# Attention gathers that leave out rows outside the unit's node tile, with shorter fills between them

**Profiler page.** How to read it: one execution, slowest core, us unless ns; L and a number is a source line. 1 busy time by engine, 2 the same in 40 slices (tenths; PEclk the granted TensorE clock), 3 DMA queues, 4 the chain that set the end, 5 groups by cost and what they waited for, 6 DMA issues and landing times. The chain is left out here.

```text
span 5204.6 us, 84805 instructions
## 1 busy us (share of the span) xinstructions
PE 3806.3 (73%) x17590; PEld 3000.8 (58%) x17591; DVE 3647.9 (70%) x9882; ACT 2135.1 (41%) x5069; POOL 3941.8 (76%) x4715
## 2 busy tenths in 40 slices
PE   1696777777777778888685777777777677777759
PEld 0344555555555567787443555555555466766646
DVE  3696888888888856566474888888888844444458
ACT  0113555555555523333113555555555423333322
POOL 2217888888888647777787888888888558888857
PEclk9897999999999989999896999999999978888879
DMA  3356677677676456667676777776777466666658
GB/s 111 115 201 200 202 202 204 202 201 202 197 203 201 136 132 138 134 132 142 116 156 176 203 203 203 202 204 199 201 201 203 119 135 125 124 127 134 131 140 233
DMA packets 664320, 883.44 MB, mean 170 GB/s; under 512 B 126257, under 2 KB 492269, under 8 KB 664013
## 3 DMA queue, kind: packets, MB, share of 16 engines
q0 software_dynamic: 261248, 529.64, 42.9%
q1 hardware_dynamic: 369907, 322.55, 20.7%
q10 hardware_dynamic: 32860, 28.05, 1.9%
HBM read 749.33 MB, written 130.59 MB: 169 GB/s over the span
## 5 line engine op out<-in xcount | busy, mean ns | idle before, releaser
L859 POOL DMA_INDIRECT kv<-kv_scratch,src_u x1760 | 1690.2, 960 | 327.6 <-POOL spacer L839 209.0
L1130 PE MATMUL sum_p<-msg,hot_s 128*128 128x273 f32 x3520 | 1082.6, 456 | 713.1 <-issue 476.8
L1318 POOL DMA_INDIRECT sum_scratch<-ysum,dest x700 | 1100.2, 1572 | 283.7 <-issue 160.9
L1130 PEld LDWEIGHTS sum_p<-msg,hot_s 128*128 128x128 f32 x3520 | 713.8, 213 | 994.7 <-issue 659.7
L1118 PE MATMUL qe<-sums,hot_q 128*128 x3520 | 898.6, 401 | 74.2 <-ACT hot_q L890 48.0
L1118 PEld LDWEIGHTS qe<-sums,hot_q 128*128 128x128 f32 x3520 | 713.1, 206 | 215.5 <-issue 84.5
L996 DVE SCALAR_TENSOR_TENSOR sums<-sums,keep,sum_p 128x273 f32 x880 | 434.0, 493 | 439.2 <-PE sum_p L1130 429.9
L899 ACT ACTIVATE hot_s<-iota_f,ndrel_u 128x128 f32<-128x128 f32 x1760 | 559.6, 391 | 334.8 <-PE sum_p L1130 334.7
L970 DVE TENSOR_TENSOR prod<-qe,kv 128x1024 f32<-128x1024 f32 x440 | 535.7, 1217 | 69.0 <-DMA kv<-kv_scratch,src_u 57.6
L839 POOL MEMSET spacer<- 128x384 bf16 x1320 | 574.1, 435 | 1.6 <-issue 0.7
L985 DVE TENSOR_TENSOR msg<-kv,turned 128x1024 f32<-128x1024 f32 x440 | 532.8, 1211 | 6.7 <-PE sum_p L1130 6.2
(11 more groups left out here) (247 smaller groups left out, 5240.0 us busy)
## 6 DMA issues: line engine op xcount, KB each, us to landing
drow<-drel_scratch SPq DMA_DIRECT2D x220, 256.0 KB
ea<-in_edge_attr SPq DMA_DIRECT2D x100, 512.0 KB, 5.1
srow<-in_src_rows SPq DMA_DIRECT2D x100, 512.0 KB, 5.3
kv<-kv_scratch,src_u POOLq DMA_INDIRECT x1760, 3.7
kv_scratch<-res SPq DMA_DIRECT2D x100, 256.0 KB, 2.1
hin<-h_scratch SPq DMA_DIRECT2D x154, 128.0 KB
h_scratch<-res SPq DMA_DIRECT2D x150, 128.0 KB, 2.5
masks<-mask_scratch SPq DMA_DIRECT2D x110, 128.2 KB
```

The source lines that it names most:

```text
L859: g.indirect_dma_start(out=kv[:, slot, :], out_offset=None, in_=KVd, in_offset=bass.IndirectOffsetOnAxis(ap=src_u[:, par, u:u + 1], axis=0 ...
L1130: ins = pe.matmul(sum_p[i][:, 0:XW], hot_s[:, q % 2, 2 * i + u, :], msg[:, q % 2, 2 * i + u, :], start=(u == 0), stop=(u == 1))
L1318: g.indirect_dma_start(out=sum_d[r], out_offset=bass.IndirectOffsetOnAxis(ap=dest[:, k, j:j + 1], axis=0), in_=ysum[:, k, j, :], in_offset ...
```

**Timings so far.**

| what | value |
| --- | --- |
| time, median of 3 runs | 5204.15 us (5203.32 to 5222.0) |
| profiled execution, its own time | 5206.33 us |
| its span in the profile | 5204.6 us |
| GpSimd busy | 3941.8 us (76%) |
| TensorE busy | 3806.3 us (73%) |
| VectorE busy | 3647.9 us (70%) |
| ScalarE busy | 2135.1 us (41%) |
| GpSimd's queue of DMA | 529.64 MB, 42.9% of 16 engines |
| moved over the whole span | 883.44 MB, mean 170 GB/s |

**Task.**

```python
q = (xn @ wq[l] + bq[l]).reshape(n, H, DH)      # n = 6250, H = 8, DH = 32
k = (xn @ wk[l] + bk[l]).reshape(n, H, DH)
v = (xn @ wv[l] + bv[l]).reshape(n, H, DH)
scores = jnp.einsum('ehd,ehd->eh', q[dst], k[src]) * scale
m = jax.ops.segment_max(scores, dst, num_segments=n)
ex = jnp.exp(scores - m[dst])
z = jax.ops.segment_sum(ex, dst, num_segments=n)
attn = ex / z[dst]
agg = jax.ops.segment_sum(attn[:, :, None] * v[src], dst, num_segments=n)
```

**Patch.** In the setup, a row of the source table whose edge isn't of the unit's node tile gets 8192 added to its node number, except in the first 48 units (the ring's first filling). The gathers get a bound of 6911, and leave out rows above it; the ring's slot then keeps what an earlier unit left there. The scratch tile that GpSimd fills after three of four gathers has 128 columns in place of 384.

```diff
+FAR = 1 << 13
+assert FAR >= NPA
...
+                    v.tensor_scalar(out=later[:, :], in0=unit_no[:, :], scalar1=float(RING * UB), scalar2=float(FAR),
+                                    op0=ALU.is_ge, op1=ALU.mult).then_inc(later_s, 1)
...
-                    v.tensor_copy(srow_f[:, :, :], srow[:, :, :]).then_inc(srcf_done, 1)
...
+                    v.wait_ge(later_s, 1)
+                    v.scalar_tensor_tensor(out=skip[:, :, :], in0=valid[:, :, :], scalar=0.0,
+                                           in1=later[:, :].unsqueeze(2).to_broadcast([P, IC, P]),
+                                           op0=ALU.is_equal, op1=ALU.mult).then_inc(skip_s, 1)
+                    v.wait_ge(skip_s, 1)
+                    v.scalar_tensor_tensor(out=srow_f[:, :, :], in0=srow[:, :, :], scalar=0.0, in1=skip[:, :, :],
+                                           op0=ALU.add, op1=ALU.add).then_inc(srcf_done, 1)
...
-                spacer = sb(ph, "spacer", [P, 3 * P], bf16)
+                spacer = sb(ph, "spacer", [P, P], bf16)
...
-                                        in_offset=bass.IndirectOffsetOnAxis(ap=src_u[:, par, u:u + 1], axis=0)
-                                    ).then_inc(ring_in[par * GB + j], 16)
+                                        in_offset=bass.IndirectOffsetOnAxis(ap=src_u[:, par, u:u + 1], axis=0),
+                                        bounds_check=NPA - 1, oob_is_err=False).then_inc(ring_in[par * GB + j], 16)
```

More of the change, by code:

```diff
@@ L167, in gnn_kernel @@
             ge0 = sb(ph, "ge0", [P, IC, P])
+            skip = sb(ph, "skip", [P, IC, P])
+            later = sb(ph, "later", [P, IC])
             valid = sb(ph, "valid", [P, IC, P])
@@ L177, in gnn_kernel @@
             drel_done, key_done, srcf_done, tr_done, tr_out, stored, nt_stored, nt_in, dve_c, zeroed, z_out_s, grp, nt_zero = s.many(13)
-            drel_b_done = s.one()
+            drel_b_done, later_s, skip_s = s.many(3)
             with nc.Block() as block:
```

**Outcome.** The edit saved 3.6% of the run time.

| | before | after |
| --- | --- | --- |
| time, median of 4 runs | 5203.73 us (5198.11 to 5222.0) | 5021.95 us (5014.4 to 5032.28) |
| span of the profiled execution | 5204.6 us | 5016.7 us |
| GpSimd busy | 3941.8 us | 3751.3 us |
| bytes on GpSimd's DMA queue | 529.64 MB | 480.06 MB |

The ratio is 0.9643, with a 95% interval of 0.9622 to 0.9664: 182 us less.

The account below looks back on a forecast made before the run. GpSimd's instruction stream was taken to bound both attention stages: 0.58 us less a quad over 440 quads is 255 us, less some 25 us for stage starts and ends and 2 us for setup, giving 4975 us, range 4895 to 5215 us.

Parts of the forecast that it names:

- GpSimd sets the pace: Both attention stages: GpSimd's gathers and fills follow without real wait, 6.09 us a quad; VectorE next at 5.05 us.
- The fill at 0.21 us: GpSimd's fill in attention: 128 columns take 0.21 us, saving 0.225 us on each of 1320 fills, 297 us.
- The gather with a bound costs the same: GpSimd's gathers in attention: with a bound still 0.96 us each, which no profile row showed.
- The forecast's way to a slower kernel: Gathers: comparing rows with the bound adds time; 0.17 us cancels the gain, 0.25 us gives 5350 us; slower 0.17.
- Something comes back by VectorE and at the ends of the stages: Attention: VectorE and TensorE waits make the quad 5.5, not 5.42 us; stage starts and ends take some 25 us.
- The 2 us for the longer setup: Setup, where rows to leave out are marked: 2 us taken off the gain.
- Fewer bytes bring nothing: Gathers' DMA: at 0.70 of its time and 201 GB/s not the limit, so leaving out rows alone brings nothing.
- The rival reading: Attention gathers, theory B of the experiments: short fill pays only with fewer rows, alone 5020 us or more; no chance given.

**Why the prediction was right, with three terms off.**

**What the change did.** Each attention stage is paced by GpSimd's stream of instructions: gathers of 128 rows of keys and values, a fill of a scratch tile behind three of four of them, and a copy behind the fourth. Four gathers with what stands between are a quad. Shortening the 1320 fills from 384 to 128 columns took 281.9 us from it, and the bound on the 1760 gathers put 97.8 us back (0.960 to 1.016 us for one). The difference is 184 us; the time fell by 182 us, from 5203.73 to 5021.95 us. The rows left out brought nothing. Forecast were 4975 us in a range of 4895 to 5215 us: right in the direction, the cause and the range, and 47 us too low. That it came so close is partly luck, since three of its terms were off and partly cancel, as told below.

**GpSimd sets the pace: right.** The forecast read it from gathers and fills that follow each other with no more than 0.17 us of gap and no wait. With the fill shortened and nothing else, the kernel took 4928.89 beside 5211.75 us, 283 us less for 281.6 us less of fills: every microsecond off that stream came off the kernel.

**The fill at 0.21 us: near.** It was taken from a fill of 128 float32 columns, and measured 0.221 us. Over 1320 fills that is 282 us saved in place of the 297 us forecast, 15 us too much.

**The gather with a bound costs the same: wrong, and the main error.** The forecast said that no row showed it. The bound costs 0.056 us a gather, 98 us in all. It is the bound and not the rows: with the bound and no row left out the kernel took 5027.52 us, with nearly every row left out 5022.56 us, and gathers had the same mean of 1.015 us in both. Beside the kernel with the short fill and no bound, at 4928.89 us, the one with the bound and no row left out takes 99 us more. The forecast's way to a slower kernel, a bound that lengthens the gather, was a real one; it came at a third of the 0.17 us that would have used up the gain.

**Something comes back by VectorE and at the ends of the stages: nothing did.** The forecast took the quad at 5.5 in place of 5.42 us and some 25 us off at the ends of the stages, in all 67 us of the 297 us of the fills (its 0.58 us a quad should be 0.59, a slip of 4 us). With the short fill alone the fills took 281.6 us less and the kernel 283 us less, so nothing came back. VectorE's waits for TensorE's sums were slack. Ahead of its additions into the node sums they fell from 430 to 177 us, first before, then with the short fill alone:

```profile
L996 DVE SCALAR_TENSOR_TENSOR sums<-sums,keep,sum_p 128x273 f32 x880 | 434.0, 493 | 439.2 <-PE sum_p L1130 429.9
```

```profile
L996 DVE SCALAR_TENSOR_TENSOR sums<-sums,keep,sum_p 128x273 f32 x880 | 433.5, 493 | 182.1 <-PE sum_p L1130 176.8
```

The forecast's gain of 229 us becomes the measured one in these steps: 15 us less for the fill, 67 us more for what didn't come back, 98 us less for the bound, which makes 183 us. The 2 us for the longer setup are too small to be told from the scatter of the runs.

**Fewer bytes bring nothing: right.** With the bound, the rows left out and the fill kept at 384 columns the kernel took 5292.44 beside 5211.75 us, 1.5% slower. And with the bound and the short fill it made no difference whether DMA moved 215 GB/s from 900 to 1400 us (no row left out, 5027.52 us) or 35 GB/s (nearly all left out, 5022.56 us). The rival reading, that DMA would be the next limit and that fewer rows make room for the shorter fill, fell with the short fill alone: it ran with all rows at 224 GB/s and DMA 0.77 busy, and its gathers stayed at 0.961 us.

**What the change left on the table.** Its better half alone is faster than the whole by about 2% (ratios to before 0.9455 and 0.9643). With no fills and no bound the kernel took 4801.64 us, 7.9% less than before. There GpSimd's instructions in a quad add up to 5.19 us, the median distance of two quads, and VectorE is busy 485 of 500 us, so little is left behind GpSimd.

**What to carry to other kernels.**

Where one engine goes from instruction to instruction without a wait, add up its instructions and leave the bytes that they move aside: the sum of the rows, 184 us, came within 3 us of the measured change of 182 us. A saving in bytes that adds to the instruction which paces the stage is a loss; cost the instruction first, with a kernel that has the new operand and saves nothing. And time the halves of a two-part change apart: one may pay for the other.

**What the runs showed of the hardware.**

- The length of an indirect gather of 128 rows of 2 KB on GpSimd (0.96 us, 1.01 to 1.02 us with a bound) didn't depend on how many rows passed the bound, and rows left out kept their packets (27,680 beside 27,612 for 346 gathers), with 0.20 MB in place of 90.49 MB. Landing took 2.1 us with nearly no bytes and 4.1 us with all. The Trainium skill, on the page "DMA: Bandwidth & Descriptors", section "Anatomy of one DMA — SWDGE (gpsimd) path", has about 2.0 us as the fixed part of such a transfer. The 2.1 us are near it; they are counted from the start of the gather on GpSimd, which takes 1.015 us of them.
- Two gathers in a row stood 0.30 us apart; with another instruction between, the gap ahead of the gather was 0.17 us (0.19 us behind a fill of one column). A fill of one column (0.12 us) between them was therefore nearly free, 0.31 us in place of 0.30.
- With an instruction behind every gather, every 84th gather had a gap of 1.35 to 1.68 us ahead of it that nothing in the profile explains; with an instruction behind one or two of four, none had. These gaps add up to 27 to 33 us of idle time in a kernel.
- TensorE's granted clock, as a mean over 900 to 1400 us, was 0.91 of 2.4 GHz before, 0.97 after and 0.99 without fills, but 0.93 in the slowest kernel (rows left out, fill of 384), so it doesn't simply follow the pace. A sum matmul took 456 ns before and 415 ns after, in the mean over the kernel. TensorE didn't bound the stage in any of them, and what raised the clock wasn't tested.
